# Expert stage of a gated attention and mixture-of-experts layer: tiles handled in pairs, first bias inside the matmul group

### What is the reference?

```python
x = x + jnp.tanh(g_xattn[0]) * xattn(_layernorm(x), ctx_768, ...)      # 16 heads
x = x + jnp.tanh(g_ffn[0]) * ffn(_layernorm(x), ...)

def ffn(x, router_w, router_b, weights1, bias1, weights2, bias2):
    x_flat = x.reshape(-1, d)
    logits = x_flat @ router_w.T + router_b
    routed_idx = jnp.argmax(logits, axis=-1)
    def expert_mlp(w1, b1, w2, b2):
        h = jax.nn.relu(x_flat @ w1 + b1)
        return jax.nn.relu(h @ w2 + b2)
    y_all = jax.vmap(expert_mlp)(weights1, bias1, weights2, bias2)
    return y_all[routed_idx, jnp.arange(n)].reshape(b, k, d)
```

### What does the change do?

VectorE, ScalarE and TensorE now step over pairs of tiles. A pair shares one PSUM bank at each place and most operations take both tiles at once: the high part, the remainder, both relus, the residual. The two normalisations stay one operation for each tile. The first bias is no longer given to ScalarE's relu but added by a small matmul at the head of each hidden group, so that ScalarE writes the relu once and VectorE takes it again from PSUM for the remainder. The stages of a pair follow each other at distances of one step, and TensorE alone works out the experts' offsets. SyncE still loads single tiles into eight buffers, and now waits for the pair that had them.

```diff
-        yr = xn2[:, 0:2, :]
+        yr = xn2[:].rearrange("p (a u) n -> p a u n", a=2)
         ido = posn[:].rearrange("p b e -> p (b e)")[:, 0:NG].bitcast(U32)
-        yo = [buf[:, b, :] for buf in (xin, xn) for b in range(GB)]
-        gn = yin_flat[:, 0:2 * D].rearrange("p (g n) -> p g n", g=2)
-        hr = yin_flat[:, 2 * D:2 * D + 2 * P].rearrange("p (g n) -> p g n", g=2)
+        yo = [buf[:, 2 * u:2 * u + 2, :] for buf in (xin, xn) for u in range(2)]
+        gn = yin_flat.rearrange("p (a u n) -> p a u n", a=2, u=2)
         b2s = qstk[0:2, 0:2, :, :].rearrange("p a b n -> p (a b n)")
-        gx = qs[:].rearrange("p a k t -> p (a k t)")[:, 0:4 * KT * P].rearrange("p (g a k t) -> p g a k t", g=2, a=2, k=KT)
-        hs = ks[:].rearrange("p a k t -> p (a k t)")[:, 0:2 * P].rearrange("p (g t) -> p g t", g=2)
+        b1s = kstk[0:2, 0:2, :, :].rearrange("p a b n -> p (a b n)")
+        gx = qs[:].rearrange("p a k t -> p (a k t)").rearrange("p (g a u k t) -> p g a u k t", g=2, a=2, u=2, k=KT)
+        hs = ks[:].rearrange("p a k t -> p (a k t)")[:, 0:4 * P].rearrange("p (g u t) -> p g u t", g=2, u=2)
...
-        def tiles_schedule(eng, fstep, lead, experts=(), scale=1):
-
-
-
-            words, held = {}, {}
-
-            def tiles(t):
+        def tiles_schedule(fstep, lead):
+
+
+            def pairs(p):
 
                 def get(d):
-                    j = t + d
-                    if not 0 <= j < TILES:
-                        return None
-                    if d in experts and j not in held:
-                        held[j] = eng.snap(((words[j // PACK] >> (5 * (j % PACK))) & (E - 1)) * scale)
-                    return (j, j % NG, j // NG, held.get(j))
+                    j = p + d
+                    return (j, j % 2, j % (NG // 2), j // (NG // 2)) if 0 <= j < PAIRS else None
                 return get
 
-            for t in range(-lead, TILES + 4):
-                if experts and 0 <= t < TILES and t % PACK == 0:
-                    words[t // PACK] = load_row(eng, 0, t // PACK, 1, E ** PACK - 1)[0]
-                fstep(tiles(t))
+            for p in range(-lead, PAIRS + 3):
+                fstep(pairs(p))
...
-                sp.dma_start(b2s[n:n + 1, :], b2hl[:, n, :]).then_inc(s_["b2_rows"], 16)
+                sp.dma_start(b2s[n:n + 1, :], b2hl[:, n, 0, :]).then_inc(s_["b2_rows"], 16)
+                sp.dma_start(b1s[n:n + 1, :], b2hl[:, n, 1, :]).then_inc(s_["b2_rows"], 16)
...
-                wait(sp, s_["f_out"], lap * NG + (n + 1 - NG))
+                wait(sp, s_["f_out"], lap * (NG // 2) + (n // 2 + 1 - NG // 2))
                 sp.dma_start(gt[:, n, :], rows[bass.ds(r, P), :]).then_inc(t_in[n], 16)
...
-                wait(pool, s_["f_out"], lap * NG + (n + 2))
+                wait(pool, s_["f_out"], lap * (NG // 2) + (n // 2 + 1))
                 carry(6).then_inc(s_["f_carry"], 1)
                 for m in (n, n + 1):
                     g_.indirect_dma_start(out=out, out_offset=bass.IndirectOffsetOnAxis(ap=ido[:, m:m + 1], axis=0),
-                                          in_=yo[m], in_offset=None, bounds_check=TOKENS - 1, oob_is_err=False
+                                          in_=yo[m // 2][:, m % 2, :], in_offset=None, bounds_check=TOKENS - 1, oob_is_err=False
                                           ).then_inc(t_out[m], 16)
...
-            def moved_hi(t):
-                j, n, lap, e = t
+            def moved_hi(p):
+                j, i, m, lap = p
                 act.wait_ge(s_["f_t"], j + 1)
                 wait(act, s_["f_h"], j + (-1))
-                a_.copy(gx[:, n % 2, 0, :, :], S[n % 2][:, 0:D].rearrange("p (k t) -> p k t", k=KT)).then_inc(s_["f_hi"], 1)
-
-            def hidden(t):
-                j, n, lap, e = t
+                a_.copy(gx[:, i, 0, :, :, :], S[i][:].rearrange("p (u k t) -> p u k t", u=2, k=KT)).then_inc(s_["f_hi"], 1)
+
+            def hidden_hi(p):
+                j, i, m, lap = p
                 act.wait_ge(s_["f_h"], j + 1)
                 wait(act, s_["f_y"], j + (-1))
-                a_.activation(hs[:, n % 2, :], ST[n % 2][:, 0:P], ACT.Relu, bias=b1c[:, bass.ds(e, 1)],
-                              scale=1.0 / WS).then_inc(s_["f_hs"], 1)
-                a_.activation(hr[H:P, n % 2, :], ST[n % 2][H:P, 0:P], ACT.Relu, bias=b1c[H:P, bass.ds(e, 1)],
-                              scale=1.0 / WS).then_inc(s_["f_hr"], 1)
-
-            def relu_out(t):
-                j, n, lap, e = t
+                a_.activation(hs[:, i, :, :], ST[i][:, 0:2 * P].rearrange("p (u t) -> p u t", u=2), ACT.Relu
+                              ).then_inc(s_["f_hs"], 1)
+
+            def relu_out(p):
+                j, i, m, lap = p
                 act.wait_ge(s_["f_y"], j + 1)
                 wait(act, s_["f_out"], j + (-1))
-                a_.activation(yr[:, n % 2, :], AV[n % 2][:, 0:D], ACT.Relu, scale=1.0 / WS).then_inc(s_["f_yr"], 1)
+                a_.activation(yr[:, i, :, :], AV[i][:].rearrange("p (u n) -> p u n", u=2), ACT.Relu,
+                              scale=1.0 / (WS * WS)).then_inc(s_["f_yr"], 1)
 
             def fstep(at_):
 
-                for d, stage in ((0, moved_hi), (-2, hidden), (-4, relu_out)):
-                    t = at_(d)
-                    if t is not None:
-                        stage(t)
-
-            tiles_schedule(act, fstep, lead=0, experts=(-2,))
+                for d, stage in ((0, moved_hi), (-1, hidden_hi), (-2, relu_out)):
+                    p = at_(d)
+                    if p is not None:
+                        stage(p)
+
+            tiles_schedule(fstep, lead=1)
...
-            def normed(t):
-
-                j, n, lap, e = t
-                dve.wait_ge(t_in[n], lap * 16 + 16)
+            def normed(p):
+
+                j, i, m, lap = p
+                for u in range(2):
+                    dve.wait_ge(t_in[2 * m + u], lap * 16 + 16)
                 wait(dve, s_["f_t"], j + (-1))
-                v_.tensor_scalar(gn[:, n % 2, :], gt[:, n, 0:D], gt[:, n, D:D + 1], gt[:, n, D + 1:D + 2],
-                                 ALU.mult, ALU.add).then_inc(s_["f_norm"], 1)
-
-            def moved_lo(t):
-                j, n, lap, e = t
+                for u in range(2):
+                    last = v_.tensor_scalar(gn[:, i, u, :], gt[:, 2 * m + u, 0:D], gt[:, 2 * m + u, D:D + 1],
+                                            gt[:, 2 * m + u, D + 1:D + 2], ALU.mult, ALU.add)
+                last.then_inc(s_["f_norm"], 1)
+
+            def moved_lo(p):
+                j, i, m, lap = p
                 dve.wait_ge(s_["f_hi"], j + 1)
-                v_.tensor_tensor(gx[:, n % 2, 1, :, :], S[n % 2][:, 0:D].rearrange("p (k t) -> p k t", k=KT),
-                                 gx[:, n % 2, 0, :, :], ALU.subtract).then_inc(s_["f_lo"], 1)
-
-            def hidden_lo(t):
-                j, n, lap, e = t
-                dve.wait_ge(s_["f_hr"], j + 1)
-                v_.tensor_tensor(hs[H:P, n % 2, :], hr[H:P, n % 2, :], hs[H:P, n % 2, :], ALU.subtract
-                                 ).then_inc(s_["f_hlo"], 1)
-
-            def finish(t):
-                j, n, lap, e = t
+                v_.tensor_tensor(gx[:, i, 1, :, :, :], S[i][:].rearrange("p (u k t) -> p u k t", u=2, k=KT),
+                                 gx[:, i, 0, :, :, :], ALU.subtract).then_inc(s_["f_lo"], 1)
+
+            def hidden_lo(p):
+                j, i, m, lap = p
+                dve.wait_ge(s_["f_hs"], j + 1)
+                v_.scalar_tensor_tensor(out=hs[H:P, i, :, :], in0=ST[i][H:P, 0:2 * P].rearrange("p (u t) -> p u t", u=2),
+                                        scalar=0.0, in1=hs[H:P, i, :, :], op0=ALU.max, op1=ALU.subtract
+                                        ).then_inc(s_["f_hlo"], 1)
+
+            def finish(p):
+                j, i, m, lap = p
                 dve.wait_ge(s_["f_yr"], j + 1)
-                wait(dve, t_out[n], lap * 16)
-                v_.scalar_tensor_tensor(out=yo[n], in0=yr[:, n % 2, :], scalar=tg[:, 1:2], in1=gt[:, n, 0:D],
+                for u in range(2):
+                    wait(dve, t_out[2 * m + u], lap * 16)
+                v_.scalar_tensor_tensor(out=yo[m], in0=yr[:, i, :, :], scalar=tg[:, 1:2], in1=gt[:, 2 * m:2 * m + 2, 0:D],
                                         op0=ALU.mult, op1=ALU.add)
-                v_.tensor_copy(ido[:, n:n + 1], gt[:, n, D + 2:D + 3].bitcast(U32)).then_inc(s_["f_out"], 1)
+                v_.tensor_copy(ido[:, 2 * m:2 * m + 2], gt[:, 2 * m:2 * m + 2, D + 2].bitcast(U32)).then_inc(s_["f_out"], 1)
 
             def fstep(at_):
-                for d, stage in ((1, normed), (0, moved_lo), (-2, hidden_lo), (-4, finish)):
-                    t = at_(d)
-                    if t is not None:
-                        stage(t)
-
-            tiles_schedule(dve, fstep, lead=1)
+                for d, stage in ((1, normed), (0, moved_lo), (-1, hidden_lo), (-2, finish)):
+                    p = at_(d)
```

(142 more changed lines are left out.)

### What did one profiled run look like?

One profiled execution on the slowest core, in us unless ns is written; L12 is line 12 of the kernel. 1 busy time (PEld: TensorE's weight loads), 2 busy tenths in 40 slices (PEclk: granted clock), 3 DMA queues, 4 the chain that ended last, 5 costly groups with the idle time before them and its releaser, 6 DMA issues.

```text
span 788.4 us, 22770 instructions
## 1 busy us (share of the span) xinstructions
PE 627.6 (80%) x7430; PEld 383.6 (49%) x7430; DVE 574.4 (73%) x1575; ACT 468.1 (59%) x996; POOL 460.1 (58%) x690
## 2 busy tenths in 40 slices
PE   1555899899999999999999998878425688889881
PEld 0322445655655655655655655555312454445540
DVE  3324777798898898898898887675443698887882
ACT  4232457667667666666666666456003588887882
POOL 3455436558768768768768764255421466665664
PEclk9976799999999999999999998899555699996996
DMA  4399568658658658658658646101044454444430
GB/s 128 95 178 201 131 179 191 135 162 202 155 171 202 154 172 202 150 175 202 150 171 204 151 118 123 55 30 58 20 138 158 127 147 136 136 144 126 133 100 0
DMA packets 77866, 110.55 MB, mean 140 GB/s; under 512 B 11558, under 2 KB 64443, under 8 KB 74688
## 3 DMA queue, kind: packets, MB, share of 16 engines
q1 hardware_dynamic: 70080, 92.23, 46.9%
q0 software_dynamic: 7680, 16.93, 6.2%
HBM read 70.68 MB, written 42.27 MB: 143 GB/s over the span
## 4 chain that ended last, share of the span: by engine, by line
PE 42%; issue 18%; DVE 16%; POOL 12%; ACT 5%; DMA 3%; SPq 1%; POOLq 1%; ACTq 0%; DVEq 0%
PE M L1177 11%; POOL out L590 8%; PE S L1078 7%; PE AV L1100 7%; PE M L1266 6%; DVE mx L815 5%; DVE xt L844 4%; DVE ot L922 3%; PE ST L1177 2%; DMA w2r<-w 2%; PE S L1205 2%; POOL carry_p L463 2%; DVE st L886 2%; PE M L1152 1%; PE S L1249 1%
## 5 line engine op out<-in xcount | busy, mean ns | idle before, releaser
L815 DVE TENSOR_REDUCE mx<-S 128x4 f32<-128x512 f32 x256 | 170.9, 684 | 28.7 <-PE S L1078 26.6
L643 ACT ACTIVATE pt<-ST 128x512 f32<-128x512 f32 x256 | 150.4, 603 | 33.4 <-PE ST L1084 32.4
L1078 PE MATMUL S<-kstk,qstk 48*128 48x128 f16 x1024 | 103.6, 225 | 17.8 <-DVE mx L815 15.9
L1100 PE MATMUL AV<-pt,v 128*18 128x128 f32 x2048 | 105.0, 283 | 5.6 <-ACT pt L643 5.6
L1084 PE MATMUL ST<-qstk,kstk 49*128 49x128 f16 x1024 | 102.7, 222 | 0.5 <-ACT pt L643 0.5
L1078 PEld LDWEIGHTS S<-kstk,qstk 48*128 48x128 f16 x1024 | 59.1, 96 | 82.8 <-issue 48.1
L463 POOL TENSOR_TENSOR carry_p<-zero_e 128x1 f32<-128x1 f32 x97 | 22.8, 235 | 112.4 <-DVE posi L837 56.3
L1177 PE MATMUL ST<-qs,w1s 128*128 128x128 f16 x576 | 68.3, 240 | 8.6 <-issue 3.9
L569 POOL DMA_INDIRECT expert_rows<-x,posi x64 | 63.3, 989 | 17.2 <-issue 17.2
L744 ACT CAST qs<-S 128x256 f16<-128x256 f32 x96 | 35.7, 372 | 59.9 <-PE S L1290 58.7
L1290 PE MATMUL S<-ident,yin 128*128 128x128 f32 x192 | 42.9, 309 | 31.9 <-DVE yin L1002 22.9
(11 more groups left out here) (182 smaller groups left out, 1504.3 us busy)
## 6 DMA issues: line engine op xcount, KB each, us to landing
x<-expert_rows SPq DMA_DIRECT2D x96, 130.0 KB
xin<-x SPq DMA_DIRECT2D x16, 512.0 KB, 7.5
yin<-ctx_t SPq DMA_DIRECT2D x16, 512.0 KB, 7.4
q_image<-qs SPq DMA_DIRECT2D x64, 128.0 KB
k_image<-ks SPq DMA_DIRECT2D x64, 128.0 KB
qstk<-q_image SPq DMA_DIRECT2D x32, 256.0 KB, 5.2
kstk<-k_image SPq DMA_DIRECT2D x32, 256.0 KB, 7.7
xres<-x SPq DMA_DIRECT2D x16, 512.0 KB, 6.4
```

The lines of the kernel that those rows point to most:

```text
L643: a_.activation(pt[:, c % NPT, :], ST[c % 2][:], ACT.Exp, scale=0.25 / (WS * WS)).then_inc(s_["exp_done"], 1)
L815: v_.reduce_max(mx[:, b, CH * cc:CH * cc + CH], S[(c + 1) % 2][:].rearrange("p (h t) -> p h t", h=CH), X).then_inc(s_["s_max"], 1)
L1078: last = t_.matmul(S[(c + 1) % 2][:, cols], qstk[row:row + STACK, n1.tri, hp, tok], kstk[row:row + STACK, n1.tri, hp, tok], start=True, st ...
L1100: last = t_.matmul(AV[b % 2][32 * i:32 * i + VW, cc * P:(cc + 1) * P], v[:, g.tri, h:h + VW], pt[:, c % NPT, i * P:(i + 1) * P], start=Tru ...
```

### How long did it take before?

| | before |
|---|---|
| time, median of three (lowest, highest) | 787.68 us (784.76, 790.0) |
| time of the profiled execution, its span | 790.28 us, 788.4 us |
| busy share of the span: TensorE, VectorE, ScalarE, GpSimd | 80%, 73%, 59%, 58% |
| VectorE busy in 640:660 us of the span | 18.11 of 20 us |
| TensorE busy in the same stretch, granted clock | 17.51 of 20 us, 1.00 |
| ScalarE, GpSimd busy in the same stretch | 17.15, 13.66 of 20 us |

### What happened to the run time?

The edit cost 13.7% of the run time.

| | before | after |
|---|---|---|
| time, median of ten runs (lowest, highest) | 787.61 us (784.76, 792.21) | 895.14 us (890.88, 901.16) |
| ratio, 95% interval | | 1.137 (1.133 to 1.140) |
| span of the profiled execution | 788.4 us | 898.4 us |
| busy share: TensorE, VectorE, ScalarE, GpSimd | 80, 73, 59, 58% | 78, 62, 45, 51% |
| mean granted clock of TensorE | 0.908 | 0.784 |

The change made the kernel slower by 107.5 us. Up to the first tile behind the pads the two traces run alike: pair 4 is normalised at 617.6 us, tile 8 was at 615.6 us. The difference arises from there on, in the 44 pairs from 4 to 47.

A forecast was written before the change was run, and what follows sets the result against it. VectorE, waiting for each load, bounds the expert stage: rounds of 3.0 + 2.7 = 5.7 us, 43 giving 245 from near 616 to 861, plus 8, 3 and 8.4: about 880. Forecast 876 us, 80% range 848 to 902.

The forecast's parts named there:

- the wait for the loads: Expert stage: the load for pair p+4 waits for finish(p), right before VectorE normalises p+4, so each round waits the whole load.
- VectorE's work on a pair: Expert stage: VectorE's operations on a pair take 2.84 us, against 3.34 us for two tiles before.
- The wait: Each pair's round in the expert stage: about 2.7 us, 2.13 to VectorE's start plus about 0.5 for the second tile.
- 3.0 us for the work with its gaps: VectorE in the expert stage: 2.84 us of operations on a pair become about 3.0 us with gaps.
- The tail: After pair 47 is normalised near 861 us: remaining rounds about 8 us, two scatters about 3, the end another 8.4.
- TensorE at the half clock adds nothing: Expert stage: TensorE, even with the half clock, fits in the 5.7 us round and adds nothing.
- The stage began: Expert stage, first pair behind the pads: pair 4 starts as before, near 616 us.
- The other side of the forecast: If loads landed in time, VectorE sets about 3.1 us a pair, kernel about 777 us; faster by over 1%: chance 0.04.

### Why was the prediction right?

The prediction was 876 us, slower by 88 us, because each load would have to wait for an operation of VectorE right before the one that needs the loaded rows. Measured were 895.1 us, +107.5.

**The cause is the wait for the loads, as forecast.** With eight tile buffers the load of pair p+4 waits until VectorE finished pair p, the last operation of one of its rounds, and the next round begins with the normalisation of pair p+4. VectorE idled 3.15 us before that in the mean of 43 rounds, where it had idled 0.2 us for 36 tiles before the change. With sixteen buffers, all else as changed, the wait vanished and the time fell from 895.1 to 819.5 us. And the same order of waits put alone into the old kernel, single tiles whose loads wait for two finishes more, took it from 787.8 to 992.9 us (one run), with a wait of 2.28 us for every tile. The same sixteen buffers under the old single tiles changed nothing (785.2 us), so it is the pairs' order that needs them.

**VectorE's work on a pair: right.** Forecast 2.84 us by operations, measured 2.87 (a 128x512 finish 0.75, a 128x512 subtraction 0.69).

**The wait was too small in the sum.** I had 2.7 us: 2.1 for a load, 0.5 for the second. It was 2.89 in the mean of 32 of the 43 rounds, and 3.94 in the 11 in which an instruction packet of 16 KB ran on the DMA engines beside the load. Of the 2.89, 0.16 us lie between the end of the last copy and the first issue (703.63 to 703.79), a step that the sum had left out. My 3.0 us for the work with its gaps was a little high, the rounds show 5.95 - 3.15 = 2.80. So a round was 5.95 us instead of 5.7: 11 us in 43 rounds. The Trainium skill, in DMA: Bandwidth & Descriptors, section Anatomy of one DMA, gives about 2.0 us fixed for a DMA on GpSimd's path, and a rate that would add 0.3 us for 130 KB, an estimate of 2.3 us; the profile after the change, on SyncE's queue, has a median of 2.1 us to landing, near enough.

**The tail was too short.** From the normalisation of pair 47 to the end I had 19.4 us (8 for its remaining rounds, 3 for two scatters, 8.4 behind them), it took 25.0. The last id copy ended at 886.0, 12.6 us after the normalisation, where I had 8, and the scatters behind it took 4.0. These rounds wait for no load; VectorE waited 5.6 us in them for ScalarE, and ScalarE for TensorE, whose granted clock was 0.50. With sixteen buffers and without the bias matmul, at a granted clock of 1.00 (746 to 753 us), the same rounds took 9.2 us. First the kernel after, then that one:

```profile
873.40 0.76 DVE L995 TENSOR_SCALAR yin<-x 128x256 f32<-128x256 f32 x2 [2.83 <-DMA x<-expert_rows]
...
885.69 0.31 DVE L1019 COPY posn<-x 128x2 uint32<-128x2 uint32 x1
```

```profile
745.88 0.73 DVE L1000 TENSOR_SCALAR yin<-v 128x256 f32<-128x256 f32 x2
...
754.91 0.16 DVE L1025 COPY posn<-v 128x2 uint32<-128x2 uint32 x1
```

So some 3.4 of the missing 4.6 us belong to the half clock and the bias matmul together, which were not taken apart. That TensorE at the half clock adds nothing was right for the 43 rounds, in which it waited for VectorE, and wrong for the last three. The stage began 1.6 us later than I put it.

**The forecast does not follow its own sum.** The parts came to about 880 us, as a span on the trace, and 876 was forecast with no reason for the 4 us less. Against the 880 stand 898.4 us of span: 1.6 at the start, 11 in the rounds, 5.6 in the tail.

**The other side of the forecast was priced wrongly.** If the loads landed in time, I said, the kernel would take 777 us. With buffers enough it took 819.5 us. Each hidden group of TensorE has a small matmul more, for the first bias. At the half clock two of them cost 0.66 us a pair, TensorE is then busy without a pause at 4.51 us a pair, and 28 of 43 rounds were of that kind (4.3 us or more). With those matmuls (and the bias) left out, and sixteen buffers, the kernel took 771.6 us, 2.3% faster than before, with rounds near 2.98 us between 653 and 734 us against 3.34 for two single tiles. One such matmul added to each single tile took the kernel of single tiles with sixteen buffers from 785.2 to 831.7 us: at the half clock the matmul itself is 0.27 us a tile, 26 us in 96 tiles, and the rest comes from a clock that stays at 0.50, where a tile takes 2.25 us against 1.67 at the full clock. So the change holds a gain, shown only with the first bias left out, a load wait that costs 76 us by its removal, and a matmul that costs 48 us once that wait is gone. In the kernel as changed TensorE would need 4.51 us of a round of 5.95, so the matmul should be mostly hidden behind the wait; taking it out there alone was not tried.

### What carries over to other kernels?

When tiles are grouped, count the buffers again in groups: the distance from the operation that frees a buffer to the one that needs its next content, in operations of the same engine, has to be longer than a load. Here four pairs over stages one step apart left a distance of zero, and 2.9 us of latency showed in every round. A small operation moved to TensorE when it is busy nine tenths of the time is to be priced at the slower clock level, and with what it costs if the clock then stays there: here 0.33 us each, and 46 to 48 us in the whole kernel where no other wait hid it.

### What did the runs show of the hardware?

**A busy TensorE can stay at the half clock.** With single tiles, sixteen buffers and one small matmul added to each tile it was busy (as the profile counts it; the ends of its matmuls are modelled) 20.00 of 20 us in every stretch from 620 to 780 us, and the granted clock was 0.50 in all of them; without that matmul the clock was at 0.84 in the first of these stretches and at 1.00 in the next six, until the stage ran out. The Trainium skill, in TensorE: Matmul & The Clock Gate, section What's actually happening, says that the clock is throttled by default and that activity releases it. By that rule these 160 us should have risen to full clock; the trace does not agree, and which activity counts stays open.

**Long load waits go with instruction packets.** In the changed kernel 12 instruction packets of 16 KB (queue q8 below) fall in the 43 rounds. Eleven ran during the eleven waits of 3.46 to 4.58 us; the twelfth began at 711.9 us, behind the packets of the load that VectorE was waiting for, in a wait of 2.88 us. The other 32 waits took 2.76 to 3.07 us, that one and one with an instruction packet of 8 KB (queue q14; 2.87 us) among them. The DMA queues of the longest wait, 667.3 to 672 us:

```profile
q1 hardware_dynamic: 288, 0.27, 21.5%
q0 software_dynamic: 96, 0.26, 15.5%
q8 instruction: 1, 0.02, 1.2%
```

The packet took 1.2% of the time of 16 engines over 4.7 us, 0.9 us on one of them. The whole profile has 65 of these packets, 1.06 MB. The waits with one are longer by 1.05 us in the mean (3.94 against 2.89), 11.6 us in the stage. This is a coincidence in time in every case, not an experiment.
